# More row buffers in two stages of a mixture-of-experts layer, and stores moved to another queue

### Which function is being tuned?

```python
def reference(x, Wq, Wk, Wv, Wo, router_w, bias, gate_w, up_w, down_w, sh_gate, sh_up, sh_down):
    xn = (x - mean(x)) / sqrt(var(x) + 1e-5)             # over the last axis, D = 1024
    # attention over the feature axis: 16 heads of 64, S = 4096
    q, k, v = (split_heads(xn @ W.T, 16) for W in (Wq, Wk, Wv))
    z = softmax(einsum('byq,byk->bkq', q, k) / sqrt(64))
    attn = merge_heads(einsum('byz,bvy->bvz', z, v)) @ Wo.T
    # 16 experts, 4 per token (two of four groups first), each gate/up/down 1024 x 1024
    scores = sigmoid(xn @ router_w.T)
    topk_idx = top4(masked(scores + bias));  tw = 2.5 * scores[topk_idx] / sum
    routed = sum over the 4 experts e of tw_e * (silu(xn @ gate_w[e]) * (xn @ up_w[e])) @ down_w[e]
    shared = (silu(xn @ sh_gate) * (xn @ sh_up)) @ sh_down      # inner size 2048
    return x + attn + routed + shared
```

### What was edited?

Result rows get seven buffers in place of three; the four new ones lie where the attention's projection lay, which the third stage was the last to read. The two adds of a tile are issued without a wait between them, and wait together for the two adds of the tile before. So that padding rows of the two halves don't hit the same rows of `out`, each half has 128 spare rows of its own. In the first stage, x has twelve buffers in place of four, SyncE's queue issues only the loads of x, and the stores of the normalised rows and their transposes go to GpSimd's queue, between them the loads of three attention weights, which GpSimd issued at the start before.

```diff
-    out = nc.dram_tensor("out", [T + P, D], F32, kind="ExternalOutput").ap()
+    out = nc.dram_tensor("out", [T + MT, D], F32, kind="ExternalOutput").ap()
...
-        xr = [cf(WORK + 4 * KB * i, D) for i in range(4)]
+        xr = [cf(o + 4 * KB * i, D) for o in (WORK, 88 * KB, 136 * KB) for i in range(4)]
+        NXR = len(xr)
...
-        yr = [cf(WORK + 2 * XB + 16 * KB + 4 * KB * i, D) for i in range(3)]
+        yr = [cf(WORK + 2 * XB + 16 * KB + 4 * KB * i, D) for i in range(3)] + [cf(4 * KB * i, D) for i in range(4)]
...
-                def group_out(g):
-                    s.wait_ge(s_xn, 4 * g + 4)
-                    for i in range(4 * g, 4 * g + 4):
-                        s.dma_start(xn_d[i * P:(i + 1) * P, 0:D // 2], xn[i].bitcast(U32)).then_inc(s_xnd, 16)
-                    s.wait_ge(s_xte, 4 * g + 4)
-                    s.dma_start(xt_d[g], xs[g % 2]).then_inc(s_xts[g % 2], 16)
-
                 for i in range(NT):
-                    if i >= 4:
-                        s.wait_ge(s_xn, i - 3)
-                    s.dma_start(xr[i % 4], x[i * P:(i + 1) * P, :]).then_inc(s_x[i % 4], 16)
-                    if i % 4 == 3 and i >= 7:
-                        group_out((i - 7) // 4)
-                group_out(NT // 4 - 1)
+                    if i >= NXR:
+                        s.wait_ge(s_xn, i - NXR + 1)
+                    s.dma_start(xr[i % NXR], x[i * P:(i + 1) * P, :]).then_inc(s_x[i % NXR], 16)
...
                 g.dma_start(rws, rwT).then_inc(s_rw, 16)
-                g.dma_start(wk_s, wkT).then_inc(s_wk, 16)
-                g.dma_start(wq_s, wqT).then_inc(s_wq, 16)
-                g.dma_start(wv_s, wv).then_inc(s_wv, 16)
+                for k in range(NT // 4):
+                    g.wait_ge(s_xn, 4 * k + 4)
+                    for i in range(4 * k, 4 * k + 4):
+                        g.dma_start(xn_d[i * P:(i + 1) * P, 0:D // 2], xn[i].bitcast(U32)).then_inc(s_xnd, 16)
+                    g.wait_ge(s_xte, 4 * k + 4)
+                    g.dma_start(xt_d[k], xs[k % 2]).then_inc(s_xts[k % 2], 16)
+                    if k == 2:
+                        g.dma_start(wq_s, wqT).then_inc(s_wq, 16)
+                    if k == 4:
+                        g.dma_start(wk_s, wkT).then_inc(s_wk, 16)
+                    if k == 6:
+                        g.dma_start(wv_s, wv).then_inc(s_wv, 16)
...
-                def add(m):
-
-                    i = 2 * tile_at(m // 2) + m % 2
-                    g.wait_ge(s_ya, m + 1)
-                    g.wait_ge(s_yv, m + 1)
-                    if m >= 1:
-                        g.wait_ge(s_add[(m - 1) % NYR], 16 * adds((m - 1) % NYR, m))
-                    g.indirect_dma_start(
...
+                def add(j):
+
+                    if j >= 1:
+                        for m in (2 * j - 2, 2 * j - 1):
+                            g.wait_ge(s_add[m % NYR], 16 * adds(m % NYR, m + 1))
+                    for m in (2 * j, 2 * j + 1):
+                        i = 2 * tile_at(j) + m % 2
+                        g.wait_ge(s_ya, m + 1)
+                        g.wait_ge(s_yv, m + 1)
+                        g.indirect_dma_start(
+                            out=out, out_offset=bass.IndirectOffsetOnAxis(ap=sidx[:, i:i + 1], axis=0),
+                            in_=yr[m % NYR], in_offset=None, bounds_check=last_out, oob_is_err=True,
+                            compute_op=ALU.add).then_inc(s_add[m % NYR], 16)
...
-                    add(2 * j)
-                    add(2 * j + 1)
+                    add(j)
```

More of the change, by code:

```diff
@@ L88, in build_nc @@
     c32[:, 178] = np.arange(P) + T + 1
+    c32[:, 179] = np.arange(P) + T + P + 1
     c16 = np.concatenate([np.eye(P), np.triu(np.ones((P, P)), 1), np.ones((P, P)), -T * np.eye(P)], axis=1)
@@ L142, in build_nc @@
         iota, tilenum, steps = k32[:, 0:160], k32[:, 0:NTILE], k32[:, 160:176]
-        pnum, pnum1, ptrash = k32[:, 176:177], k32[:, 177:178], k32[:, 178:179]
+        pnum, pnum1, ptrash = k32[:, 176:177], k32[:, 177:178], [k32[:, 178:179], k32[:, 179:180]]
         W = [120 * KB, 24 * KB, 72 * KB]
@@ L203, in build_nc @@
         s_rw, s_wq, s_wk, s_wv, s_wo = (sem(n) for n in ("rw_ld", "wq_ld", "wk_ld", "wv_ld", "wo_ld"))
-        s_x = sems("x_loaded", 4)
+        s_x = sems("x_loaded", NXR)
         s_var, s_sd, s_rstd, s_xn = sem("variance"), sem("deviation"), sem("rstd"), sem("normalised")
@@ L280, in sync @@
                 span_in(1)
-                s.dma_start(out[T:T + P, :], x[0:P, :]).then_inc(s_trash, 16)
+                s.dma_start(out[T:T + MT, :], x[0:MT, :]).then_inc(s_trash, 16)
                 s.wait_ge(s_cw, 1)
@@ L303, in pool @@
             def pool(g):
-                last_row, last_token, last_out = g.to_reg(NEXP * P - 1), g.to_reg(T - 1), g.to_reg(T + P - 1)
+                last_row, last_token, last_out = g.to_reg(NEXP * P - 1), g.to_reg(T - 1), g.to_reg(T + MT - 1)
                 g.dma_start(rws, rwT).then_inc(s_rw, 16)
-                g.dma_start(wk_s, wkT).then_inc(s_wk, 16)
-                g.dma_start(wq_s, wqT).then_inc(s_wq, 16)
-                g.dma_start(wv_s, wv).then_inc(s_wv, 16)
+                for k in range(NT // 4):
[10 more added lines that the diff above has]
+                        g.dma_start(wv_s, wv).then_inc(s_wv, 16)
                 g.wait_ge(s_grB, 1)
@@ L343, in tile_in @@
                             bounds_check=last_token, oob_is_err=False).then_inc(s_xg[j % 2], 16)
-                def add(m):
-                    i = 2 * tile_at(m // 2) + m % 2
-                    g.wait_ge(s_ya, m + 1)
-                    g.wait_ge(s_yv, m + 1)
-                    if m >= 1:
-                        g.wait_ge(s_add[(m - 1) % NYR], 16 * adds((m - 1) % NYR, m))
-                    g.indirect_dma_start(
-                        out=out, out_offset=bass.IndirectOffsetOnAxis(ap=sidx[:, i:i + 1], axis=0),
-                        in_=yr[m % NYR], in_offset=None, bounds_check=last_out, oob_is_err=True,
-                        compute_op=ALU.add).then_inc(s_add[m % NYR], 16)
+                def add(j):
[10 more added lines that the diff above has]
+                            compute_op=ALU.add).then_inc(s_add[m % NYR], 16)
                 g.wait_ge(s_gidx, 1)
@@ L631, in norm @@
                     a.wait_ge(s_rstd, i + 1)
-                    a.activation(xn[i], xr[i % 4], AF.Identity, bias=nm[:, i:i + 1],
+                    a.activation(xn[i], xr[i % NXR], AF.Identity, bias=nm[:, i:i + 1],
                                  scale=rs[:, i:i + 1]).then_inc(s_xn, 1)
@@ L744, in stats @@
                 def stats(i):
-                    v.wait_ge(s_x[i % 4], 16 * (i // 4 + 1))
-                    xb = xr[i % 4]
+                    v.wait_ge(s_x[i % NXR], 16 * (i // NXR + 1))
+                    xb = xr[i % NXR]
                     b = bst[i % 2]
@@ L1017, in slot_rows @@
                 v.tensor_scalar(gidx, r_tok, 1.0, 0.0, ALU.subtract, ALU.max)
-                v.tensor_scalar(r_pad, r_tok, 0.0, ptrash, ALU.is_equal, ALU.mult)
+                for a in range(2):
+                    half = lambda ap: ap.rearrange("p (j a) -> p a j", a=2)[:, a, :]
+                    v.tensor_scalar(half(r_pad), half(r_tok), 0.0, ptrash[a], ALU.is_equal, ALU.mult)
                 v.drain()
```

### Where does the old version spend its time?

One profiled execution on the slowest core, in us unless ns is written; L12 is line 12 of the kernel. 1 busy time (PEld: TensorE's weight loads), 2 busy tenths in 40 slices (PEclk: granted clock), 3 DMA queues, 4 the chain that ended last, 5 costly groups with the idle time before them and its releaser, 6 DMA issues.

```text
span 3033.8 us, 48980 instructions; the slowest of 8 cores (2954.3 to 3033.8 us)
## 1 busy us (share of the span) xinstructions
PE 2722.2 (90%) x18950; PEld 1785.0 (59%) x18950; DVE 776.8 (26%) x1676; ACT 662.3 (22%) x1206; POOL 669.0 (22%) x584
## 2 busy tenths in 40 slices
PE   2588999999999989995999859996799999997997
PEld 1343444444444457763777637774577777765775
DVE  2454112223221112221222212221222222222222
ACT  2532111122111112221222212221122222221221
POOL 0000000000000014331433314332333334323331
PEclk9889999999999999997999979998899999998999
DMA  8859444334437684379434884368644774477443
GB/s 190 249 164 160 93 109 104 95 79 98 104 95 134 117 224 78 71 144 190 87 77 71 146 189 87 75 93 197 132 82 92 126 141 84 72 143 145 81 67 62
DMA packets 97920, 360.56 MB, mean 119 GB/s; under 512 B 40208, under 2 KB 40464, under 8 KB 87184
## 3 DMA queue, kind: packets, MB, share of 16 engines
q0 software_dynamic: 72384, 280.91, 49.7%
q1 hardware_dynamic: 25312, 76.52, 8.1%
HBM read 1022.90 MB, written 150.73 MB: 387 GB/s over the span
## 4 chain that ended last, share of the span: by engine, by line
PE 75%; DMA 19%; issue 2%; POOL 1%; ACT 1%; SPq 1%; DVE 1%; DVEq 0%; POOLq 0%; ACTq 0%
PE pheap L602 30%; PE pheap L621 15%; PE pheap L539 15%; DMA out<-heap 14%; PE pheap L557 10%; DMA heap<-x 5%; PE pheap L584 2%; PE pheap L409 1%; PE pheap L473 1%; PE pheap L514 1%; PE pheap L523 1%; POOL heap L394 1%; SPq L260 0%; ACT heap L632 0%; DMA heap<-down_d,heap 0%
## 5 line engine op out<-in xcount | busy, mean ns | idle before, releaser
L602 PE MATMUL pheap<-heap 128*128 128x256 bf16 x10112 | 1146.0, 276 | 166.5 <-DVE heap L840 161.7
L602 PEld LDWEIGHTS pheap<-heap 128*128 128x128 bf16 x10112 | 1001.5, 99 | 314.9 <-issue 169.9
L621 PE MATMUL pheap<-heap 128*128 128x512 bf16 x2528 | 560.3, 380 | 6.7 <-DMA heap<-down_d,heap 6.7
L840 DVE TENSOR_TENSOR heap<-pheap,heap 128x256 bf16<-128x256 f32 x632 | 267.3, 425 | 855.2 <-ACT heap L723 855.2
L539 PE MATMUL pheap<-heap 128*128 128x512 bf16 x2048 | 447.8, 379 | 0.0
L352 POOL DMA_INDIRECT out<-heap x158 | 251.3, 1591 | 815.8 <-DMA out<-heap 711.3
L723 ACT ACTIVATE heap<-pheap 128x256 bf16<-128x256 f32 x632 | 241.5, 384 | 852.2 <-PE pheap L602 852.2
L621 PEld LDWEIGHTS pheap<-heap 128*128 128x128 bf16 x2528 | 244.5, 98 | 287.8 <-issue 9.2
L539 PEld LDWEIGHTS pheap<-heap 128*128 128x128 bf16 x2048 | 200.2, 98 | 237.3
L557 PE MATMUL pheap<-heap 128*128 128x512 bf16 x1536 | 332.8, 379 | 0.0
L850 DVE TENSOR_SCALAR heap<-pheap,heap 128x512 f32<-128x512 f32 x158 | 118.7, 751 | 586.6 <-PE pheap L621 368.2
(11 more groups left out here) (132 smaller groups left out, 1002.5 us busy)
## 6 DMA issues: line engine op xcount, KB each, us to landing
heap<-x SPq DMA_DIRECT2D x64, 512.0 KB, 5.9
down_d<-downw POOLq DMA_DIRECT2D x16, 2048.0 KB, 17.3
out<-heap SPq DMA_DIRECT2D x32, 512.0 KB, 2.9
xn_d<-heap SPq DMA_DIRECT2D x33, 256.0 KB, 5.8
xt_d<-heap SPq DMA_DIRECT2D x8, 1024.0 KB, 8.2
heap<-xt_d SPq DMA_DIRECT2D x8, 1024.0 KB, 8.7
heap<-shg POOLq DMA_DIRECT2D x2, 2048.0 KB, 24.6
heap<-shu POOLq DMA_DIRECT2D x2, 2048.0 KB, 28.7
```

The lines of the kernel that those rows point to most:

```text
L602: mm = t.matmul(bank(ft % 2, MT, MT * i), ww[:, c * FF + ft * P:c * FF + (ft + 1) * P], xT[j % 2][:, c * MT:(c + 1) * MT], start=(c == 0), ...
L621: mm = t.matmul(bank(b + half), gp[j % 2][:, f * MT + a * P:f * MT + (a + 1) * P], wd[:, f * D + half * 512:f * D + half * 512 + 512], sta ...
L840: TT(gp[j % 2][:, ft * MT:(ft + 1) * MT], bank(ft % 2, MT, MT), gf[n % 2][:, 0:MT], ALU.mult).then_inc(s_gp, 1)
```

### What were the times without the change?

| what | us |
|---|---|
| time, median of 3 runs (lowest, highest) | 3083.2 (3053.16, 3263.07) |
| time of the profiled execution | 3035.33 |
| span of its slowest core (core 7) | 3033.8 |
| shortest span of a core in it (core 4) | 2954.3 |
| TensorE matmul busy | 2722.2 (90%) |
| GpSimd busy | 669.0 (22%) |
| VectorE busy, ScalarE busy | 776.8, 662.3 |
| share of the chain of waits: TensorE, DMA | 75%, 19% |
| of that, adds to `out`; loads of x | 14%, 5% |

### What was predicted before the run?

The prediction took TensorE as the last stage's limit except for stalls before the gate matmuls. From the profiled 3035 us, gains of 95, 20 and 5 us gave 2915, raised to 2935 us for the median; range 2865 to 3005.

### Did it help?

Run time went down by 3.7%.

| kernel | us, median (lowest, highest) | runs | ratio to the kernel before, 95% interval |
|---|---|---|---|
| before | 3068.18 (3044.46, 3263.07) | 4 | 1 |
| after | 2935.43 (2932.31, 2986.6) | 4 | 0.9625 (0.9583 to 0.9666) |

The change made the kernel faster by 3.8%. In some executions, whichever kernel runs, the cores of one die, or of both, show a lower clock; ratios leave such executions out, and where two kernels are compared core by core, it is on cores that were not touched.

What follows compares the result with a forecast made beforehand.

Steps and rivals of the forecast that it cites:

- What bounds the last stage: Last stage: TensorE is the limit except for 161.7 us before the gate matmuls, waiting on result rows no add has freed.
- Which half of the change removes it: Last stage: seven buffers let TensorE run three and a half tiles ahead; a tile's two adds land together.
- Lone loads cost nothing: Last stage: with seven buffers, single expert loads, some 36 us each, should no longer cost time.
- Three loads in a row: Last stage: 108 us of DMA against 67 us of tiles leaves 20 to 25 us stall in each of three stretches.
- The 95 itself: Last stage: about 95 us should go, of 162 us of stalls and some 20 us of lost clock.
- The first stage: First 110 us: later weights and deeper loads of x move no fewer bytes, so 20 us gained.
- The end: End of the kernel: the last add no longer waits for its partner, 5 us gained.
- The allowance for the median: Whole kernel: runs' median lay above the profile, so the forecast was raised from 2915 to 2935 us.
- The way to no gain: Last stage: expert loads are the true limit, only some 20 us go, near 3050 us; chance of within 2% 0.12.

### Why was the prediction right, and where its terms were off?

The forecast was 2935 us and faster; 2935.43 us was measured, ratio 0.9625 (0.9583 to 0.9666). The main cause of the gain: in the last stage an expert's load no longer holds up TensorE through the adds queued behind it, since a tile's two adds go out together and wait one tile later, while the results go into row buffers that are deep enough: TensorE's idle time before the gate matmuls fell from 166.5 us to 4.6, and 105.6 us of waiting for gathered rows came in its place. With that part alone the kernel took 0.9764 (0.9702 to 0.9826) of the time before, some 72 us of 3050 (53 to 91); with the first stage's part alone, where x is loaded ahead of the stores and the weights, 0.9901 (0.987 to 0.9931), some 30 us (21 to 40). The exact hit is partly luck, of errors that cancel.

- **What bounds the last stage: right.** The forecast took the stall of 161.7 us before the gate matmuls for result rows that no add had freed, not for VectorE's own work. That wait is gone in the trace after, and it came back as 135.9 us on core 6 with paired adds but three buffers.
- **Which half of the change removes it: half right.** The forecast gave the gain to "seven buffers" and let the paired adds only land together. With seven buffers and serial adds the wait for rows was gone as well, and yet 159 us of waiting for gathers stood in its place and core 6 was 61 us slower than with the whole change. What decides is where GpSimd waits: it issues in program order, and its wait for the first add sits ahead of the next gather and the next load. Against the kernel with the first stage's part alone, taking that wait out of the tile was worth 38 and 48 us on cores 6 and 7 even with three buffers, against 8 and 14 for the four buffers alone; both together were worth 69 and 80 (by the means of several executions 40 and 46, 7 and 20, 73 and 83).
- **Lone loads cost nothing: nearly right.** A lone load is an expert's weights with no other load in the tiles beside it. On cores 0 to 5, where loads stand mostly apart, the waits in the last stage fell from 78 to 130 us to 15 to 36.
- **Three loads in a row: the term that was mis-sized.** The forecast left 20 to 25 us of loss in each of three stretches where the three streams load new experts one after the other, 60 to 75 us in all. On core 6 such a stretch lost 38 us, hardly under the 44 us read before the change on core 7, and five stretches with loads lost 38, 36, 16, 11 and 10 us, 111 in all. The forecast counted from when the weights are needed; in fact the rows of a tile were needed first: one gather landed 38 us after it was issued, behind an expert's load, and was needed after 23. With rows fetched three tiles ahead instead of two the waits for gathers on core 6 went from 105.6 to 2.1 us, and some 23 us of waits for weights remained; the one time that can be compared was 2868.67 us, without an interval, and in other executions of that kernel cores 6 and 7 took up to 2957 and 2961 us. So the last stage brought about 72 us where 95 were forecast. The 95 itself doesn't come out of the forecast's terms: 162 us of stalls and 20 of clock less 60 to 75 leave 107 to 122, and no reason is given for the difference.
- **The first stage: too small.** 20 us were taken because no bytes were saved; the part alone gave some 30, and the second half of the Gram matrix started 41 us sooner on core 7, 36 on average of the cores. The bytes nearly stayed (up to that start on core 7, from GB/s and time, 39.8 MB before and 37.6 after), but DMA had been idle for 31 of 177 us (shares of 0.96, 0.78 and 0.76 in three stretches of core 7) and after is idle for 2 of 140 (core 6), so nearly all of that idle time went. Issuing the weights later, and nothing else, brought only 8 of the 36 us; the rest is the deeper buffers and the separate queue, which no run took apart.
- **The end: too large.** On the slowest core the last two adds now go out 3.4 us apart instead of 7.0, but from the last one to the end of the span it takes 14.3 us instead of 12.0, so about 1 us is left of the 5.
- **The allowance for the median: not needed.** 20 us were added because the runs before lay above the profiled execution (3035.33). After, the profiled execution took 2938.24 and the median was 2935.43. Profile to profile the gain was 97 us, and by the ratio some 114 of 3050, where 120 were forecast; the 20 us made up for the difference.
- **The way to no gain: in part what happened.** It was that freed waits come back as waits for gathers and weights. On cores 6 and 7, which set the time, about two thirds came back so (154.9 and 161.7 us before, 105.6 and 101.4 after), and as waits for gathers, not for weights; on the other six, 12 to 28%.

The Trainium skill, in "DMA: Bandwidth & Descriptors", section "Queues, rings and completion order", describes each queue as a ring of its own on every DMA engine, with the engines taking turns between queues. What the trace shows is the order within one queue: GpSimd stood 26 to 33 us for an add issued behind an expert's load in its queue, and 5 to 7 us for one with no load ahead of it, as here before the change:

```profile
1313.81 1.57 POOL L352 DMA_INDIRECT out<-heap  x1 [6.53 <-DMA out<-heap]
```

No run here put the loads into another queue, so the turns between queues aren't shown.

### What carries over to other kernels?

A wait in the program of an engine that only issues transfers holds up all that its program issues behind it: before adding buffers, look at what stands behind the wait, and move it to where its result is needed. A buffer and a wait can hide each other: here, by the means of several executions, the buffers alone gave 7 and 20 us on the two slowest cores, the pairing alone 40 and 46, and both together 73 and 83, so test them together. When a queue carries long loads, small transfers behind them have to be asked for earlier than the load is long (here a gather landed after 38 us and was needed after 23), and the slowest core's order of loads decides, not the mean core's.

### What did the runs show of the hardware?

- A stall costs more than its length. Sixteen transposes took 1.06 us in full flow and 1.87 after a wait of 15 us, and the clock granted in the stretch with three loads was 0.87, against 0.99 in the stretch before. It fits that these cores gained more time than their waits fell: core 6 gained 79 us, of which 21.5 were there when the second tile of the last stage began and 49 are shorter waits, which leaves 8.
- The order of issue set how busy the DMA engines were. With three expert loads in a row their busy share was 0.98 over 126 us after the change and 0.87 over 138 us before, with nearly the same bytes (23.8 and 24.3 MB); it was 0.98 with paired adds and three row buffers too, and 0.90 with seven buffers and one add after the other. Over 60 us of the first stage it was about 1 after and 0.78 before.
